# A wait on GpSimd in front of a rope sum, and a later place for three subtractions, in an attention and mixture-of-experts kernel

### What does this kernel compute?

```python
h = layernorm(layernorm(x)) * ln_scale + ln_bias          # inner norm of the attention layer
c_q, c_kv = h @ w_down_q.T, h @ w_down_kv.T
q, k, v = heads(c_q @ w_up_q.T), heads(c_kv @ w_up_k.T), heads(c_kv @ w_up_v.T)
q, k = rope(q), rope(k)            # even' = e*cos - o*sin, odd' = e*sin + o*cos
attn = softmax(q @ k.T / 8) @ v
x = x + layernorm(join(attn) @ w_out.T + layernorm(x))
p = softmax(layernorm(x) @ router); w, idx = top_k(p, 2); w = softmax(w)
x = x + layernorm(sum_k w_k * expert[idx_k](layernorm(x)))
```

### What was edited?

In stretches 8, 12, 16, 20, 24 and 28 (`g >= PAIRS` with `PAIRS` = 8, and `g % PAIRS` 0 or 4) GpSimd waits in front of its rope sum of step 7 until VectorE has made its low part of step 6. The second of the two subtractions per batch that fill the low halves of `z_rows` (`low_rows`) moves on VectorE from step 14 of the batch's stretch 5 to step 10 of its stretch 6. The wait of the scatters for these halves, which was one for both, is now one for each half, ahead of the first scatter that reads it.

```diff
-LOW_AT = ((5, 12), (5, 14))
+LOW_AT = ((5, 12), (6, 10))
+HELD_PAIRS, HELD_STEP = (0, 4), 7
...
                 for i, (n, t, k) in enumerate(here):
                     if (t, k) == (0, 0):
                         pool.wait_ge(ranked, n + 1)
-                        pool.wait_ge(z_lo_done, CHUNKS * (n + 1))
+                    if t % HALF_TILES == 0 and k == 0:
+                        pool.wait_ge(z_lo_done, CHUNKS * n + t // HALF_TILES + 1)
                     if 2 * s + i:
                         pool.wait_ge(probs_done, g * KEY_TILES + 2 * s + i)
                     send(n, t, k)
...
                     if g < LAST - 1:
+                        if s == HELD_STEP and g >= PAIRS and g % PAIRS in HELD_PAIRS:
+                            pool.wait_ge(lo_dve, low_parts_done(g, s - 1)[1])
                         if s in ROPE_STEPS:
                             rope_add(g + 2, ROPE_STEPS.index(s))
```

### What does the profiler show before the change?

How to read it: one execution, slowest core, us unless ns; L and a number is a source line. 1 busy time by engine, 2 the same in 40 slices (tenths; PEclk the granted TensorE clock), 3 DMA queues, 4 the chain that set the end, 5 groups by cost and what they waited for, 6 DMA issues and landing times.

```text
span 1478.9 us, 44934 instructions
## 1 busy us (share of the span) xinstructions
PE 1393.8 (94%) x17744; PEld 925.7 (63%) x17744; DVE 1196.3 (81%) x2686; ACT 1057.3 (71%) x2062; POOL 1121.3 (76%) x642
## 2 busy tenths in 40 slices
PE   3899999999999999999999999999999999999986
PEld 1366666666666666666666655666666566688875
DVE  7898888888888888888898899788988987954356
ACT  2777777778877967778777867777778677735356
POOL 5688887988787787889787878899877888534462
PEclk8899999999999999999999999999999999999998
DMA  6544444533233234333233323233333243154112
GB/s 182 122 113 142 135 144 133 170 112 95 65 89 93 75 78 106 85 84 84 77 98 83 84 70 87 74 88 79 78 88 82 77 124 120 42 129 101 49 42 71
DMA packets 112510, 142.28 MB, mean 96 GB/s; under 512 B 33328, under 2 KB 59952, under 8 KB 111920
## 3 DMA queue, kind: packets, MB, share of 16 engines
q1 hardware_dynamic: 109232, 133.14, 34.3%
q0 software_dynamic: 3072, 6.30, 1.5%
HBM read 16.42 MB, written 24.38 MB: 28 GB/s over the span
## 4 chain that ended last, share of the span: by engine, by line
PE 77%; DVE 8%; ACT 5%; issue 4%; POOL 2%; another core or an unknown queue 1%; DVEq 0%; ACTq 0%; POOLq 0%
PE psum L876 13%; PE psum L984 13%; PE psum L982 12%; PE psum L1003 7%; PE psum L1007 7%; PE psum L1005 7%; PE psum L1075 4%; DVE probs_lo L1590 4%; PE psum L860 3%; PE psum L902 3%; PE psum L1104 3%; PE psum L893 2%; DVE scan_out L1554 1%; ACT ahead L1242 1%; POOL probs_lo L2034 1%
## 5 line engine op out<-in xcount | busy, mean ns | idle before, releaser
L1254 ACT ACTIVATE probs<-psum 128x512 f32<-128x512 f32 x1024 | 618.9, 607 | 237.3 <-PE psum L984 236.7
L2034 POOL TENSOR_TENSOR probs_lo<-probs 128x1024 f16<-128x1024 f32 x295 | 642.4, 2182 | 167.1 <-ACT probs L1254 163.4
L1003 PE MATMUL psum<-cv,probs 128*128 128x66 f16 x4096 | 475.9, 192 | 4.0 <-DVE probs_lo L1590 2.6
L1005 PE MATMUL psum<-cv,probs 128*128 128x64 f16 x4096 | 475.5, 193 | 0.0
L1007 PE MATMUL psum<-cv,probs_lo 128*128 128x66 f16 x4096 | 474.3, 192 | 0.0
L1554 DVE CUSTOM_DVE_ANT_0 scan_out<-psum,ahead 128x512 f16<-128x512 f32 x512 | 347.2, 686 | 133.6 <-PE psum L876 114.1
L1005 PEld LDWEIGHTS psum<-cv,probs 128*128 128x128 bf16 x4096 | 380.2, 97 | 110.4 <-issue 2.5
L1003 PEld LDWEIGHTS psum<-cv,probs 128*128 128x128 bf16 x4096 | 385.3, 97 | 64.1 <-DVE probs_lo L1590 3.6
L982 PE MATMUL psum<-q_both,k_twice 128*128 128x512 f16 x1024 | 388.1, 379 | 3.4 <-ACT probs L1254 3.2
L984 PE MATMUL psum<-q_max,k_ones 65*128 65x512 f16 x1024 | 390.6, 381 | 0.0
L1007 PEld LDWEIGHTS psum<-cv,probs_lo 128*128 128x128 f16 x4096 | 379.8, 98 | 0.0
(11 more groups left out here) (224 smaller groups left out, 1778.4 us busy)
## 6 DMA issues: line engine op xcount, KB each, us to landing
t_swapped<-t_sin SPq DMA_DIRECT2D x248, 128.0 KB, 2.1
k_twice<-qk_hi SPq DMA_DIRECT2D x128, 128.0 KB
slots<-oacc SPq DMA_DIRECT2D x25, 512.0 KB, 3.1
q_lone<-qk_hi SPq DMA_DIRECT2D x64, 128.0 KB, 2.4
q_both<-qk_hi SPq DMA_DIRECT2D x64, 128.0 KB
q_both<-qk_lo SPq DMA_DIRECT2D x64, 128.0 KB
q_max<-qk_hi SPq DMA_DIRECT2D x64, 128.0 KB
k_ones<-qk_lo SPq DMA_DIRECT2D x64, 128.0 KB
```

Source lines behind the costliest of these rows:

```text
L1003: pe.matmul(acc, high[:, q * P:(q + 1) * P, 1], v[:, 0:VLO], start=opens, stop=False, skip_group_check=True)
L1005: pe.matmul(acc[:, 0:DH], high[:, q * P:(q + 1) * P, 1], v[:, VLO:VW], start=False, stop=False, skip_group_check=True)
L1254: act.activation(probs[s % 4][:, i, :], score_ps[tile % SCORE_BANKS], ACT.Exp, scale=SCALE).then_inc(probs_done, 1)
L2034: pool.tensor_tensor(probs_lo[s % 4][:].rearrange("p a n -> p (a n)"), p, p.bitcast(BF16).rearrange("p (n two) -> p n two", two=2)[:, :, 1 ...
```

### What were the times without the change?

| what | value |
|---|---|
| time, median of 3 (lowest, highest) | 1489.13 us (1481.62, 1492.87) |
| profiled execution: its own time | 1480.69 us |
| profiled execution: span | 1478.9 us |
| granted TensorE clock, mean | 0.983 |
| PE busy | 1393.8 us (94%) |
| DVE busy | 1196.3 us (81%) |
| POOL (GpSimd) busy | 1121.3 us (76%) |
| ACT busy | 1057.3 us (71%) |
| GpSimd low parts (L2034), 295 | 642.4 us, mean 2182 ns |
| VectorE low parts (L1590), 217 | 353.6 us, mean 1630 ns |
| GpSimd rope sums (L2018), 122 of them | 166.5 us, mean 1365 ns |
| chain that ended last | PE 77%, DVE 8%, ACT 5%, issue 4%, POOL 2% |

### What happened to the run time?

The edit hardly moved the run time (+0.33%).

The changed kernel is slower by a third of a per cent. Over 42 runs of each, its median is 1490.79 us (1484.13 to 1499.97) against 1485.50 us (1479.20 to 1493.35); the ratio is 1.0033, with a 95% interval of 1.0022 to 1.0045, or about 4.9 us.

The account below looks back on a forecast made before the run. The prediction took TensorE to bound the kernel where the change acts; 0 to +2 us for the hold and -1 us for the moved subtractions summed to 0 us, give or take 2, so 1487 us, range 1479 to 1494.

Parts of the forecast that it names:

- 0 to +2 us for the hold: GpSimd's wait before its step 7 rope sum: net cost 0 to +2 us over six stretches, its delay expected to be absorbed.
- -1 us for the moved subtractions: Three low-row subtractions on VectorE: at most 3.5 us leave a crowded place, TensorE waiting for perhaps a third: -1 us.
- The step that failed: At TensorE's waits: the change costs time only if it makes TensorE wait for GpSimd or for the rotated rows.
- The delay of 1.6 us: In stretch 12, GpSimd's low part of step 7 moves back by 1.60 us; TensorE reads it three steps later.
- away from or into VectorE's work: GpSimd's rope sum of step 9 was to move away from or into VectorE's work by about a microsecond.
- saw no overlap in stretch 12: In stretch 12, GpSimd's sum of step 7 (1.27 us) and VectorE's low part of step 6 (1.22 us) did not overlap.
- The scatter: Whole kernel: three times of before lay at 1481.62 to 1492.87 us, a scatter larger than the effect.
- The strongest way to slower: Held sum pushes GpSimd's chain 1.6 us in all six stretches, TensorE feels it all: 10 us, 1499 us; over 1% slower: 0.05.

### Why was the prediction wrong?

The prediction said no change: 0 us, 1487 us, with 0 to +2 us for the hold and -1 us for the moved subtractions. The time of after, 1490.79 us, lies in its range of 1479 to 1494, and the change is within 1%; but the kernel is slower by 0.33% (interval 0.22 to 0.45), which it did not forecast.

**The main cause is the hold.** Alone it made the kernel slower by 0.42% (interval 0.24 to 0.61, about 6.2 us); in 22 stretches instead of six it cost 1.17%, 17.4 us; and 22 waits that delay nothing gave a ratio of 1.0014 with an interval of 0.9995 to 1.0033, which holds zero. Before, in stretch 8, GpSimd's sum ran while VectorE worked on PSUM and met nothing. Held back by 3.5 us in stretch 8, it pushed GpSimd's next three instructions onto the two of VectorE that read two operands from SBUF: the key difference and the low part of step 8. The latter went from 1.20 to 2.08 us there, and took 2.08 in all six held stretches of the changed kernel. VectorE then gives the row maxima later, and TensorE waits for those (14.4 us in 13 waits before, 20.1 us in 26 waits after). With 22 holds, a low part of 2.08 us in place of 1.20 is followed in stretch 13 by a new wait of TensorE of 0.97 us for the maxima, and that stretch grew by 1.1 us. That a longer VectorE is enough is shown by one more VectorE instruction of 0.67 us in each of 22 stretches, which cost 0.29% (interval 0.09 to 0.49, about 4.3 us); why the holds cost more than in proportion stays open.

**The step that failed** is the one that priced GpSimd's delay by who reads GpSimd's results: the change, it said, "costs time only if it makes TensorE wait for GpSimd or for the rotated rows". It reckoned a low part 1.60 us late, found that TensorE reads it three steps later, and took the delay as absorbed. For that reader it was right: TensorE's waits for GpSimd's low parts were 1.3 us before and 1.2 after. The delay of 1.6 us was right as well: GpSimd's low part of step 7 began 18.97 us after the start of stretch 8 before and 20.52 us after it with the hold alone, 1.55 us later. But the cost came by another way: a VectorE instruction with two SBUF operands got longer when GpSimd was at work on SBUF, and TensorE waits for VectorE. The prediction named the possibility (the sum would move "away from or into VectorE's work") and gave it no price of its own. The price was in the trace of before: there VectorE's low parts, the same instruction 217 times, took 1.20 to 1.22 us where they met nothing and up to 4.4 us where GpSimd was already at work, and their mean was 1630 ns.

The Trainium skill, page "SBUF — State Buffer", section "🔬 SBUF: two separate sides", calls the port pair of VectorE and GpSimd "an **exclusive lock**, not a bandwidth split": a VectorE instruction with two SBUF inputs and a GpSimd instruction that reads SBUF exclude each other, and the one that started first keeps it to its end. The trace agrees: with the hold alone, VectorE's low part began at 383.00, GpSimd's sum ended at 384.00, and the low part ended 1.08 us later; GpSimd's next, begun at 383.97, took 2.87 us in place of the 1.89 it takes when nothing is in its way.

**What the hold saved was lost again in the same stretch.** Before, in stretch 20, VectorE's low part of step 6 took 4.41 us beside the sum of step 7 (and 4.44 in stretch 21, which has no hold). The timeline of the kernel before, VectorE and then GpSimd:

```profile
850.79 4.41 DVE L1590 TENSOR_TENSOR probs_lo<-probs 128x1024 f16<-128x1024 f32 x1
...
849.14 1.90 POOL L2034 TENSOR_TENSOR probs_lo<-probs 128x1024 f16<-128x1024 f32 x1
851.00 1.27 POOL L2018 TENSOR_TENSOR rot<-rot,t_swapped 128x512 f32<-128x512 f32 x1
852.22 1.89 POOL L2034 TENSOR_TENSOR probs_lo<-probs 128x1024 f16<-128x1024 f32 x1
```

It ends 1.1 us after the third GpSimd instruction, and TensorE waited 2.6 us for VectorE right behind it. With the hold that wait is gone. But TensorE's waits in stretch 20, before and then with the hold alone, are

```profile
PE psum L876 <- DVE max_all L1554: 2.6, 1, 2.6
```

and

```profile
PE psum L877 <- DVE max_all L1555: 3.3, 3, 2.1
```

The step 9 of the stretch fell from 6.19 to 3.24 us, and step 13 rose from 3.38 to 5.59, with a new wait of 2.1 us; the stretch took 40.72 us before and 41.75 with the hold. Nearly the same wait of step 13, 2.0 us, stands in the profile with the moved subtraction alone, in which there was no hold and the low part of step 6 took 1.93 us. So a bad overlap taken away in step 6 uncovers the next wait of the stretch. Nor does it take a hold to be rid of it: low parts of over 4 us came twice in the profile before, twice with the waits that delay nothing, once with the longer VectorE work, and not at all in the two profiles with only a moved subtraction. The prediction, which saw no overlap in stretch 12, did not look at stretch 20; that would not have changed its sign.

**The moved subtraction** was given -1 us. Alone it measured +0.13% (interval -0.06 to 0.32, about 1.9 us), so a loss is likelier than a gain but not shown. Part of the step failed visibly: it took the old place, step 14 of the stretch before, as crowded (1.16 us, behind a low part of 3.16 us) and did not look at the new one. There it took 1.94, 2.06 and 1.77 us in the three stretches with the move alone, and the low part behind it 2.91 in the first. Put four steps later still, it took 0.69, 0.69 and 1.77 us, and the kernel then took what it took before (ratio 0.9998, interval 0.9976 to 1.0021).

**The scatter** was judged rightly for three runs (1481.62 to 1492.87 us), and the word "larger than the effect" too; 42 runs of each resolve an effect of 4.9 us.

The strongest way to slower that was named, 1.6 us in each of six stretches and 1499 us, had the right culprit and a unit too large (measured: 0.8 to 1.0 us for a hold), with the loss coming by way of VectorE and not of GpSimd's own results, of which it spoke.

### What carries over to other kernels?

Before a wait is put on GpSimd, ask what its later instructions will then run beside: here a shift of GpSimd by 1.55 us made a VectorE instruction take 2.08 us in place of 1.20. List VectorE's instructions with two SBUF operands and GpSimd's that read SBUF over one stretch, find the gaps in which VectorE works on PSUM, and keep GpSimd's work in those. A guard against one bad overlap pays only if its delay does not make another behind it, and its price is read by repeating it (22 holds instead of six) where one alone is near the scatter.

### What did the runs show of the hardware?

- A VectorE instruction does not only lose to one GpSimd instruction: it lost to three in a row (4.41 us instead of 1.20), while in other places it got in between two back-to-back ones (with the hold alone it ended at 385.08, with GpSimd's second begun at 383.97). What decides between the two was not tested.
- VectorE instructions with a PSUM operand were not lengthened by GpSimd: the row-maxima scan took 0.68 us at 379.59 in stretch 8 of the run with the hold alone, beside GpSimd's sum at 379.20, and that sum took 1.28 us, as usual. In the profile before, all 512 of these scans took 0.66 to 0.69 us.
- A wait of TensorE of 2.12 us, in stretch 14 after, was followed by a drop of the granted clock. The stretches view of the kernel after (first its columns) shows 0.52 for 3.5 us, that is, the lower level of 1.2 GHz nearly throughout:

```profile
core 0: us, PE busy (x) PEld busy (x) DVE busy (x) ACT busy (x) POOL busy (x), PEclk, DMA share, GB/s
...
635.00:638.50 3.50, 3.50 (x21) 1.57 (x20) 1.41 (x4) 0.22 (x1) 2.01 (x1) 0.52 0.03 5
```

The matmuls of 512 columns then follow each other every 0.43 us where 0.22 us was usual. The drop lasted 3.4 us. Half of that, 1.7 us, is what it took from the work, as an estimate from these numbers; stretch 14 grew by 4.3 us with it. The profile with the moved subtraction alone had the same drop in the same stretch. A wait of such a length is not always followed by one: with the hold alone TensorE waited 2.09 us in stretches 12 and 20, and the clock did not drop. With the hold alone there was no drop between 100 and 1284 us, while the kernel before had one, at 1178.8 us in stretch 28; the kernel with the hold lost its 6.2 us all the same, so the clock is no part of the main cause. It does blur stretch 28, which the hold alone seems to leave as long as it was (41.59 us in both).
